# Residual and accumulator loads of the last stage move from the SyncE queue to the GpSimd queue

### Which function is being tuned?

```python
xn = _layernorm(x, axis=-1)
x = x + attn(xn) + ffn(xn)      # x: 2 x 8192 x 1024, float32
# attn: h, gate = split(xn @ in_proj_w.T)
#       h = (causal grouped conv(h) + conv_b) * silu(gate)
#       m = silu(layernorm(h) @ fc_w.T + fc_b) @ cproj_w.T + cproj_b
#       return (m + h) @ out_w.T
# ffn:  h = silu(w1(xn)) * w2(xn); h = gelu(h1(h)); h = gelu(h2(h)); return w3(h)
```

### Which lines change?

The loads of `scr` (`acc_*`) and of `x` (`xr_*`) in the last stage leave SyncE's list and go into GpSimd's list, behind the 16 panels of their own batch and ahead of the panels of the next one. They keep their buffers and the wait for the tile two before them. SyncE's list keeps the stores. VectorE waits on the semaphores of the other queue. Sizes and arithmetic stay the same.

```diff
@@ the list of GpSimd, last stage, after the 16 panels of (grp, half)
+                for tc in range(grp * 8, min((grp + 1) * 8, n_tc)):
+                    ii = _fin.index((grp, half, tc))
+                    wadd(f"acc_{tc}_{half}",
+                         af[:, f_acc + (ii % 2) * 512: f_acc + (ii % 2) * 512 + 512],
+                         scr_d[tc * 128:(tc + 1) * 128,
+                               half * 512:(half + 1) * 512], -1, 0)
+                    wadd(f"xr_{tc}_{half}",
+                         af[:, f_xrd + (ii % 2) * 512: f_xrd + (ii % 2) * 512 + 512],
+                         x_d[HALO + tc * 128: HALO + (tc + 1) * 128,
+                             half * 512:(half + 1) * 512], -1, 0)
@@ the loop in which GpSimd issues its list
+                if key.startswith("acc_") or key.startswith("xr_"):
+                    pre, tc2, half2 = key.split("_")
+                    tc2, half2 = int(tc2), int(half2)
+                    ii = fin_idx[(tc2 // 8, half2, tc2)]
+                    if ii == 0 and pre == "acc":
+                        wait(gpsimd, f"bc_{n_nt - 1}")
+                        saq_wait_all(gpsimd, LAST_SPILL)
+                    if ii == 0 and pre == "xr":
+                        wait(gpsimd, f"hna_{n_nt - 1}_{IC - 1}")
+                    if ii >= 2:
+                        pg, ph, pt = fin_order[ii - 2]
+                        wait(gpsimd, f"fin_{pt}_{ph}")
@@ the loop in which SyncE issues its list
-                elif key.startswith("acc_") or key.startswith("xr_"):
...
-                    if ii >= 2:
-                        pg, ph, pt = fin_order[ii - 2]
-                        wait(sync, f"fin_{pt}_{ph}")
@@ the list of SyncE, last stage, per tile
-        sadd(f"acc_{tc}_{half}",
...
-        sadd(f"xr_{tc}_{half}",
...
         sadd(f"ost_{tc}_{half}",
@@ VectorE, last stage
-                    sload_wait(vector, f"acc_{tc}_{half}")
-                    sload_wait(vector, f"xr_{tc}_{half}")
+                    w_wait(vector, f"acc_{tc}_{half}")
+                    w_wait(vector, f"xr_{tc}_{half}")
```

More of the change, by code:

```diff
@@ L254, in build_program @@
     if trunc is None:
+        _fin = []
+        for grp in range(n_grp):
+            for half in range(2):
+                for tc in range(grp * 8, min((grp + 1) * 8, n_tc)):
+                    _fin.append((grp, half, tc))
         for grp in range(n_grp):
@@ L955, in build_program @@
     for ii, (grp, half, tc) in enumerate(fin_order):
-        sadd(f"acc_{tc}_{half}",
-             af[:, f_acc + (ii % 2) * 512: f_acc + (ii % 2) * 512 + 512],
-             scr_d[tc * 128:(tc + 1) * 128, half * 512:(half + 1) * 512])
-        sadd(f"xr_{tc}_{half}",
-             af[:, f_xrd + (ii % 2) * 512: f_xrd + (ii % 2) * 512 + 512],
-             x_d[HALO + tc * 128: HALO + (tc + 1) * 128,
-                 half * 512:(half + 1) * 512])
         sadd(f"ost_{tc}_{half}",
```

### What did one profiled run look like?

How to read it: one execution, slowest core, us unless ns; L and a number is a source line. 1 busy time by engine, 2 the same in 40 slices (tenths; PEclk the granted TensorE clock), 3 DMA queues, 4 the chain that set the end, 5 groups by cost and what they waited for, 6 DMA issues and landing times.

```text
span 3922.5 us, 37841 instructions; the slowest of 8 cores (3897.2 to 3922.5 us)
## 1 busy us (share of the span) xinstructions
PE 3289.8 (84%) x14744; PEld 1437.1 (37%) x14744; DVE 548.4 (14%) x996; ACT 888.9 (23%) x1007; POOL 348.2 (9%) x663
## 2 busy tenths in 40 slices
PE   2778999999999888899999999989999456666533
PEld 1333444444444333344444444434443122222211
DVE  3222000000000221100000000022232513411111
ACT  2223121111111013311111211101129635321000
POOL 0000000000000210000000000021000010011100
PEclk9889999999999999999999999999999677789766
DMA  3333444444444453444444444454222043345544
GB/s 87 65 62 64 71 75 76 76 75 76 76 78 79 80 91 65 68 74 78 77 76 72 79 76 76 75 85 73 38 40 41 14 69 53 62 70 84 109 110 107
DMA packets 116240, 284.41 MB, mean 73 GB/s; under 512 B 13281, under 2 KB 37986, under 8 KB 116066
## 3 DMA queue, kind: packets, MB, share of 16 engines
q0 software_dynamic: 94896, 239.41, 38.3%
q1 hardware_dynamic: 21170, 42.58, 3.5%
HBM read 504.54 MB, written 16.78 MB: 133 GB/s over the span
## 4 chain that ended last, share of the span: by engine, by line
PE 78%; DMA 8%; DVE 4%; ACT 4%; issue 3%; DVEq 1%; SPq 1%; ACTq 0%; POOLq 0%; POOL 0%
PE ps_mm L473 45%; PE ps_mm L404 12%; DMA af<-x 3%; DMA ab<-cprojT 3%; PE ps_mm L684 3%; PE ps_mm L717 3%; PE ps_mm L527 3%; PE ps_mm L640 3%; PE ps_tok L527 3%; PE ps_mm L798 2%; ACT L935 2%; PE ps_mm L770 2%; PE ps_tok L982 1%; PE ps_mm L982 1%; DVE ab L433 1%
## 5 line engine op out<-in xcount | busy, mean ns | idle before, releaser
L473 PE MATMUL ps_mm<-ab 128*128 128x512 bf16 x8192 | 1772.7, 379 | 6.9 <-DVE ab L433 4.2
L473 PEld LDWEIGHTS ps_mm<-ab 128*128 128x128 bf16 x8192 | 801.6, 98 | 978.1 <-issue 17.8
L404 PE MATMUL ps_mm<-ab 128*128 128x512 bf16 x2048 | 466.8, 387 | 63.1 <-DVE ab L433 62.0
L487 ACT ACT_TABLE_LOAD x128 | 164.2, 1283 | 808.6 <-PE ps_mm L473 808.6
L512 DVE TENSOR_TENSOR ab<-ab 128x512 bf16<-128x512 bf16 x128 | 54.5, 426 | 1947.7 <-DMA ab<-w3R 1899.5
L487 ACT ACTIVATE ab<-ps_mm,params_s 128x512 bf16<-128x512 f32 x256 | 176.1, 688 | 633.8 <-PE ps_mm L473 632.3
L404 PEld LDWEIGHTS ps_mm<-ab 128*128 128x128 bf16 x2048 | 200.0, 100 | 326.7 <-issue 108.2
L798 PE MATMUL ps_mm<-ab 128*128 128x512 bf16 x512 | 147.0, 446 | 96.7 <-DMA ab<-cprojT 81.4
L770 PE MATMUL ps_mm<-ab 128*128 128x512 bf16 x512 | 140.5, 442 | 75.0 <-ACT ab L780 51.0
L419 ACT ACT_TABLE_LOAD x64 | 82.1, 1283 | 500.6 <-PE ps_mm L404 500.6
L433 DVE SCALAR_TENSOR_TENSOR ab<-ps_mm,params_s,ab 128x512 bf16<-128x512 f32 x128 | 96.0, 750 | 430.0 <-PE ps_mm L404 424.0
(11 more groups left out here) (71 smaller groups left out, 1596.7 us busy)
## 6 DMA issues: line engine op xcount, KB each, us to landing
ab<-h1T POOLq DMA_DIRECT2D x128, 512.0 KB, 5.3
ab<-h2T POOLq DMA_DIRECT2D x128, 512.0 KB, 5.2
ab<-w12T POOLq DMA_DIRECT2D x64, 512.0 KB, 5.1
ab<-w3R POOLq DMA_DIRECT2D x128, 128.0 KB, 3.2
ab<-fcT POOLq DMA_DIRECT2D x32, 512.0 KB, 5.5
ab<-cprojT POOLq DMA_DIRECT2D x64, 256.0 KB, 4.4
af<-x SPq DMA_DIRECT2D x17, 512.0 KB, 3.6
scr<-af SPq DMA_DIRECT2D x32, 256.0 KB, 2.9
```

The lines of the kernel that those rows point to most:

```text
L404: ins = tensor.matmul(ps_mm[bank][:, 0:NT], pan3[:, k, :], xn(k, c0 + t2 * NT, NT), start=(k == 0), stop=(k == HC - 1))
L473: ins = tensor.matmul(ps_mm[bank][:, 0:NT], pan3[:, kk, :], src_t(k, t2 * NT, NT), start=(k == 0), stop=(k == FC - 1))
L487: ins = scalar.activation(dst_t(m, t2 * NT, NT), ps_mm[bank][:, 0:NT], AF.Gelu, bias=0.0, scale=params[:, psc + m:psc + m + 1])
```

### How fast was the old version?

| | |
|---|---|
| time, median of 4 runs | 4232.74 us |
| lowest and highest run | 3911.9 and 4507.6 us |
| the profiled execution's own time | 3924.02 us |
| span of its slowest core | 3922.5 us |
| TensorE busy | 3289.8 us (84%) |
| VectorE busy | 548.4 us (14%) |
| GpSimd busy | 348.2 us (9%) |
| VectorE's last-stage waits for matmuls, for loads of `x` | 115.6 us, 140.3 us |

### Faster or slower?

New time over old: 0.9814, so faster.

The kernel after takes 3843.24 us (median of 7 runs), the kernel before 3919.54 us (median of 10). In some executions the cores of one half of the chip are granted a lower clock and take longer; the ratios, and the times given for the experiments, leave those executions out, and of each profile only cores that were not slowed are read here. The ratio is 0.9814, with a 95% interval of 0.9801 to 0.9828: about 73 us, or 1.9%, faster.

The account below looks back on a forecast made before the run. Last-stage loads queued behind stores were taken to bound the kernel: a batch's evictions fall from 47 to 25 us, saving 22 x 4 = 88 us of 3922.5; with 0 to 2 us a batch charged, it forecast 3832 us, range 3806 to 3864.

Parts of the forecast that it names:

- The path: Last-stage evictions: VectorE's 140 us of waits for x all lie on the path, in seven of eight tiles of each batch.
- The structure of a round: Last-stage evictions: tiles 0 and 1 find their data, then three rounds of two tiles, about 7.4 us each.
- The landing: Loads on the weight queue in the last stage: 4.5 us estimated with twice the traffic, against panels' 3.1 us.
- Late panels: Next batch's panels, issued after tile 5: about 5 us, inside the round ending at tile 7; charged 0 to 2 us a batch.
- The strongest way to the other side: Weight queue serves loads one after another: round 18.5 us, batch's evictions 58 us, late panels 5 us three times; about 3980 us.

### Why was the prediction right, and where it missed?

**The main cause is that two tiles' loads are in flight instead of one.** Before, the loads of tile n+1 stood in one in-order list behind the store of tile n, and the store waits until tile n is finished; the second buffer was there and was never filled ahead. With the loads put back on SyncE's queue but placed two tiles ahead of the stores (and with 8 semaphores for that queue in place of 4, so that none holds a load back), the kernel took 0.9758 of the time before, at least as good as the change's 0.9814. With the loads on GpSimd's queue but only one tile ahead, it took 1.0029. So the order in the list gave the gain, and the queue nothing: on SyncE's queue the evictions of the four batches (VectorE's finishing of their tiles) even added up to 105.6 us against 112.2 on GpSimd's, a difference whose cause was not tested.

The Trainium skill, DMA: Bandwidth & Descriptors, section "Issuing engines are not separate DMA queues", says that transfers started by different engines run on the same 16 DMA engines, and that issuing from several saves the sequencer's issue time only. The traces fit that: with one tile in flight the `x` load landed in 3.6 us from GpSimd and in 3.9 us from SyncE, with two in 4.9 us from GpSimd and in 4.6 us (5.0 us on another core) from SyncE.

**The path: right.** The prediction held that all of VectorE's 140 us of waits for `x` lay on the path to the end, and that 88 us of them could go. They fell by 74 us, to 66, and the time by about 73.

**The structure of a round: right in part.** The prediction said that the first two tiles of a batch would find their data and that the six others would come in three rounds of two. VectorE's records show the two tiles without a wait in every batch. Pairs they show in some batches, as in the first of the slowest core, with waits of 6.04 us and 0.44 us; in its fourth batch the six waits lie between 1.43 and 3.82 us, one for each tile. The sum holds as a mean over a batch, not as a picture of every round.

**The landing: mis-sized.** The prediction took 4.5 us for a load with twice the traffic, as an estimate, which made a round 7.4 us, a batch's evictions 25 us and the saving 88 us. The loads' median was 4.6 us for `scr` and 4.9 us for `x`, but the nine landings of `x` on the chain of the slowest core took 3.75 to 6.85 us, 5.6 us in the mean (4.9 to 5.6 us on cores 0 to 3); in each round of the first batch four loads are issued within 2.6 to 3.0 us. The evictions of a batch took 28 us (112.2 us for four, 187.1 before), so 75 us were saved there: 13 us less than forecast, and this is why the gain stayed just under 2% where over 2% had been held likeliest. With the bytes of each load halved, the landing was 3.3 us and the kernel took 3825.54 us: the missing microseconds are bytes in flight together.

**The time itself came closer than the saving, by luck.** The terms of the prediction give 3922.5 - 88 = 3834.5 us, and 0 to 2 us a batch on top of that, not 3832. From 3922.5 to 3832 is a saving of 90.5 us; measured were about 73 us, 17 us less, while 3832 and the measured 3843.24 us lie only 11 us apart. The sum started from the slowest core of one execution, and the executions of the kernel before that the ratio counts took 3911.04 to 3921.41 us: a start that was too high hid part of the miss.

**Late panels: about the right size.** The next batch's weight panels now stand in the list behind the loads, and 0 to 2 us a batch were allowed for that. The three gaps, each from the last add of a batch to the first eviction of the next, grew from 86.7 to 89.9 us together, 1 us each. Not all of that need belong to the panels: with the loads on SyncE's queue, two tiles ahead, no panel stands behind a load, and the gaps were 88.4 us. After the first batch a panel behind the loads took 6.54 us and landed at 3663.43 us, and the last add of the batch before it ended at 3663.12 us. The lateness takes something away: in the kernel before, 7 matmuls of the second batch ran during the evictions of the first, in the kernel after none.

**The strongest way to the other side did not come.** It was that the weight queue would serve loads one after another, 18.5 us for a round. Rounds took 8 to 9 us ((28 - 3) / 3 in the mean, 9.06 us for the first), and GpSimd spent 0.54 us on each load; so the landings of a round overlap.

### What carries over to other kernels?

In an in-order list of transfers, a store that waits for a result holds back every load behind it, so a double buffer is a double buffer only if the list has the next loads ahead of that store; the profile shows it as a wait for a load in nearly every tile (28 of 32 here), with a store issue of the same queue in the chain before it. Changing the order is enough: here the same queue, reordered, gave at least what a second queue gave. When the overlap doubles the traffic, size the rounds with a longer landing, not with that of one load alone: here the 3.9 us of `x` became 4.9 us in the median, and 5.6 us in the mean of those on the chain.

### What did the runs show of the hardware?

The landing followed the bytes in flight, and not the issuing engine: medians of 3.1 to 4.2 us, over the cores that were read, with 512 KB of loads under way (one tile, or two with half the bytes), 4.0 to 5.2 us with 1 MB, from either queue.

TensorE's clock fell about as much in the shorter idle time of the first batch's evictions. The busy time by stretch of the kernel before and of the kernel after, evictions of one batch and matmuls of the next (us of the stretch, busy us and instructions of PE, PEld, DVE, ACT, POOL, granted clock as a share of full speed, DMA share, GB/s):

```profile
3645.00:3692.00 47.00, 4.42 (x9) 1.08 (x10) 11.06 (x16) 0.00 (x0) 0.53 (x1) 0.53 0.42 122
3692.00:3720.00 28.00, 27.97 (x121) 11.89 (x118) 0.00 (x0) 0.00 (x0) 7.91 (x15) 0.93 0.58 94
```

```profile
3634.00:3663.00 29.00, 0.00 (x0) 0.00 (x0) 10.95 (x16) 0.00 (x0) 8.51 (x16) 0.55 0.69 176
3663.00:3694.00 31.00, 29.49 (x125) 12.87 (x128) 0.43 (x2) 0.00 (x0) 8.46 (x16) 0.93 0.54 107
```

In 47 us with little work the granted clock was 0.53, in 29 us with none 0.55, near the lower of the two levels of 1.2 and 2.4 GHz, and the batch that follows got 0.93 both times: in these rows, ending the idle time 18 us earlier gave nothing back on the clock. The same rows show the DMA share of the evictions going from 0.42 to 0.69, and 122 to 176 GB/s.
